# Widening a graph network's edge counts on two engines, into a ring of two pieces

## The diff under test

`counts` now holds two pieces (14 blocks of 512 instead of 8). ScalarE widens only the first unit of each piece (4 blocks) and VectorE the second (3 blocks), each with a semaphore of its own; a unit waits for the one four units before it instead of two. VectorE does this in each step between making the next selection and adding the step's sums. The source and destination indices are kept in 16 bits, `pre_n` shares the memory of `gate_r`, and `cols_i` lies in the early room.

```diff
+RING_UNITS = 2 * len(UNITS)
...
-        src_all = sb("src_all", [P, TILE_COLS], I32)
-        dst_rel = sb("dst_rel", [P, TILE_COLS])
-        cols_i = sb("cols_i", [P, TILE_WINDOW], I32)
+        src_all = sb("src_all", [P, TILE_COLS], I16)
+        dst_rel = sb("dst_rel", [P, TILE_COLS], BF16)
...
-        pre_n = sb("pre_n", [P, CHUNK])
...
+        pre_n = gate_r
...
-        counts = sb("counts", [P, len(UNITS), UNIT_BLOCKS, CHUNK], F32R)
+        counts = sb("counts", [P, 2, PIECE, CHUNK], F32R)
...
+        def unit_of(p, u):
+
+            a, e = UNITS[u]
+            return (raw[:, p % 2, :, a * QUARTER:e * QUARTER].rearrange("p q (k d) -> p k q d", d=QUARTER),
+                    counts[:, p % 2, a:e, :].rearrange("p k (q d) -> p k q d", d=QUARTER))
...
-                wait(sp, expanded, (i + k.strips) * STRIP_UNITS + (p - 2) * len(UNITS) + len(UNITS))
+                for u in range(len(UNITS)):
+                    wait(sp, expanded[u], (i + k.strips) * PIECES + (p - 1))
...
                 def expand(i, p):
 
-                    for u, (a, e) in enumerate(UNITS):
-                        unit = k.unit(i, p, u)
-                        act.wait_ge(raw_loaded[p % 2], k.pieces_loaded(i, p))
-                        wait(act, unit_used, unit - 1)
-                        act.sem_inc(turns[1], 1)
-                        of = raw[:, p % 2, :, a * QUARTER:e * QUARTER].rearrange("p q (k d) -> p k q d", d=QUARTER)
-                        to = counts[:, u, 0:e - a, :].rearrange("p k (q d) -> p k q d", d=QUARTER)
-                        nc.scalar.activation(to, of, ACT.Copy).then_inc(expanded, 1)
+                    act.wait_ge(raw_loaded[p % 2], k.pieces_loaded(i, p))
+                    wait(act, unit_used, k.unit(i, p, 0) - (RING_UNITS - 1))
+                    act.sem_inc(turns[1], 1)
+                    of, to = unit_of(p, 0)
+                    nc.scalar.activation(to, of, ACT.Copy).then_inc(expanded[0], 1)
...
+                def expand(i, p):
+
+                    dve.wait_ge(raw_loaded[p % 2], k.pieces_loaded(i, p))
+                    wait(dve, unit_used, k.unit(i, p, 1) - (RING_UNITS - 1))
+                    dve.sem_inc(turns[4], 1)
+                    of, to = unit_of(p, 1)
+                    ops.tensor_copy(to, of).then_inc(expanded[1], 1)
...
                         select_next(k, c, s, STEPS)
+                        if has_dense or s > 0:
+                            for p in STEP_PIECES[s]:
+                                expand(i, p)
...
-                        pe.wait_ge(expanded, k.unit(i, p, u) + 1)
+                        pe.wait_ge(expanded[u], k.piece(i, p) + 1)
```

More of the change, by code:

```diff
@@ L11 @@
 U8 = mybir.dt.uint8
+I16 = mybir.dt.int16
 I32 = mybir.dt.int32
@@ L56 @@
 UNITS = ((0, 4), (4, 7))
-UNIT_BLOCKS = 4
 STEP_PIECES = ((0, 1), (2,), (3, 4), (5, 6), (7, 8), (9,), (10, 11), (12, 13))
@@ L288, in gnn @@
         t_in = limits_i.bitcast(F32)
-        assert taken[0] <= BLOCKS * 2 * H + len(UNITS) * UNIT_BLOCKS * CHUNK
+        assert taken[0] <= BLOCKS * 2 * H + 2 * PIECE * CHUNK
         dst_i = carve(TILE_COLS, I32)
+        src_i = carve(TILE_COLS, I32)
+        cols_i = carve(TILE_WINDOW, I32)
         base_f = carve(TILE_COLS)
@@ L335, in gnn @@
         src_staged = sem("src_staged")
-        turns = [sem(f"{name}_turns") for name in ("pool", "act", "pe", "sp")]
+        turns = [sem(f"{name}_turns") for name in ("pool", "act", "pe", "sp", "dve")]
         gathered = [sem(f"gathered{i}") for i in range(SLOTS)]
@@ L357, in gnn @@
         raw_loaded = [sem("raw_loaded0"), sem("raw_loaded1")]
-        expanded = sem("expanded")
+        expanded = [sem("expanded_act"), sem("expanded_dve")]
         unit_used = sem("unit_used")
@@ L632, in _ @@
             const(nc.gpsimd.iota(base_i, pattern=[[TILE_NODES, TILE_COLS]], base=-MARGIN, channel_multiplier=0))
-            const(nc.gpsimd.iota(cols_i[:, :], pattern=[[1, TILE_WINDOW]], base=0, channel_multiplier=0))
+            const(nc.gpsimd.iota(cols_i, pattern=[[1, TILE_WINDOW]], base=0, channel_multiplier=0))
             const(nc.gpsimd.iota(h_old[0][:, 0:KEYS].bitcast(I32), pattern=[[1, KEYS]], base=1, channel_multiplier=0))
@@ L724, in _ @@
         def _(act):
-            for to, of in ((src_all[:, :], src), (w[:, :], weights), (b[:, :], biases), (b2_row, dec_b2)):
+            for to, of in ((src_i, src), (w[:, :], weights), (b[:, :], biases), (b2_row, dec_b2)):
                 act.dma_start(to, of).then_inc(loaded, 16)
@@ L968, in _ @@
             done(ops.tensor_copy(limit, limit_i))
-            done(ops.tensor_copy(cols_f[:, :], cols_i[:, :]))
+            done(ops.tensor_copy(cols_f[:, :], cols_i))
             done(ops.tensor_copy(dump, dump_i))
@@ L1032, in _ @@
             dve.wait_ge(loaded, 16 * N_LOADS)
+            done(ops.tensor_copy(src_all[:, :], src_i))
             done(ops.tensor_tensor(b_rz[:, :], b[:, B_IH:B_IH + 2], b[:, B_HH:B_HH + 2], ALU.add))
@@ L1271, in dense @@
                 select_next(k, c0 - 1, STEPS - 1, STEPS)
+                for p in STEP_PIECES[0]:
+                    expand(0, p)
                 add_first_dense(k, c0)
@@ L1534, in sum_piece @@
                             for half in range(2):
-                                last = mm(strip_ps[:, :], parts[:, block, half, :], counts[:, u, at, :],
+                                last = mm(strip_ps[:, :], parts[:, block, half, :], counts[:, p % 2, a + at, :],
                                           start=(block == 0 and half == 0), stop=(block == BLOCKS - 1 and half == 1))
@@ L1633, in _ @@
             choose(pe, general, gathering, dense)
-ROOM = (BLOCKS * 2 * H + len(UNITS) * UNIT_BLOCKS * CHUNK + 2 * PIECE * CHUNK // 4 + SLOTS * GT * 2 * H + 2 * GT * TILE_WINDOW)
+ROOM = (BLOCKS * 2 * H + 2 * PIECE * CHUNK + 2 * PIECE * CHUNK // 4 + SLOTS * GT * 2 * H + 2 * GT * TILE_WINDOW)
 def kernel(x, src, dst, L0_gnn_enc_w1, L0_gnn_enc_b1, L0_gnn_enc_w2, L0_gnn_enc_b2, L0_gnn_conv_w, L0_gnn_gru_wih,
```

## The program it belongs to

```python
def step(h, w):
    m = h @ w
    agg = segment_sum(m[src], dst, num_segments=n_nodes)
    gi = agg @ gru_wih.T + gru_bih
    gh = h @ gru_whh.T + gru_bhh
    ir, iz, i_n = split(gi, 3, axis=1)
    hr, hz, h_n = split(gh, 3, axis=1)
    r, z = sigmoid(ir + hr), sigmoid(iz + hz)
    n = tanh(i_n + r * h_n)
    return (1.0 - z) * n + z * h
h = scan(step, h, conv_w)          # 5 layers
```

## The kernel as it stood

| | before |
|---|---|
| time, median of 3 | 6745.54 us |
| the profiled execution: time, span | 6738.5 us, 6736.8 us |
| GpSimd busy | 4921.8 us (73%) |
| TensorE busy | 5292.5 us (79%) |
| ScalarE busy | 3379.8 us (50%) |
| VectorE busy | 2318.0 us (34%) |
| chain that ended last | POOL 59%, issue 19%, PE 12%, DMA 5%, ACT 2%, DVE 2% |

### Its profile

The page is one execution under the profiler, slowest core; times in us unless marked ns, Lnnn a source line. Parts: engine busy times, 40 slices in busy tenths (PEclk is TensorE's granted clock), DMA queues, the critical chain, the costliest instruction groups (busy, mean ns, idle before and its releaser), DMA issues.

```text
span 6736.8 us, 88638 instructions
## 1 busy us (share of the span) xinstructions
PE 5292.5 (79%) x23613; PEld 3834.3 (57%) x23613; DVE 2318.0 (34%) x6331; ACT 3379.8 (50%) x3607; POOL 4921.8 (73%) x4817
## 2 busy tenths in 40 slices
PE   3576766666666669988878989887988887898988
PEld 2343434343344457766656767665766665666666
DVE  6455555554555412222222222222222222222223
ACT  1333333333333336666535666654666653666665
POOL 1577777777777667777767777776777776777776
PEclk9656565666655679999989999998999998999999
DMA  4444444444444466666766666676666666666665
GB/s 135 137 149 140 145 148 148 146 148 144 148 148 144 150 203 204 201 199 200 210 217 188 201 200 201 200 240 184 202 197 200 200 205 220 189 195 195 195 195 160
DMA packets 773280, 1217.69 MB, mean 181 GB/s; under 512 B 95969, under 2 KB 579298, under 8 KB 767042
## 3 DMA queue, kind: packets, MB, share of 16 engines
q0 software_dynamic: 230160, 628.54, 31.5%
q1 hardware_dynamic: 542592, 586.17, 27.9%
q10 hardware_dynamic: 434, 1.81, 0.1%
HBM read 1036.30 MB, written 179.83 MB: 181 GB/s over the span
## 4 chain that ended last, share of the span: by engine, by line
POOL 59%; issue 19%; PE 12%; DMA 5%; ACT 2%; DVE 2%; SPq 1%; POOLq 0%; DVEq 0%; ACTq 0%
POOL messages L669 58%; PE strip_ps L1535 4%; PE agg_ps L1437 4%; DMA messages<-table,src_stage 3%; ACT counts L849 1%; DMA table<-table_stage 1%; PE table_ps L1380 0%; SPq L490 0%; DMA h_old<-states 0%; SPq L427 0%; PE r_ps L1453 0%; PE z_ps L1453 0%; PE table_ps L1476 0%; PE r_ps L1457 0%; PE z_ps L1457 0%
## 5 line engine op out<-in xcount | busy, mean ns | idle before, releaser
L669 POOL DMA_INDIRECT messages<-table,src_stage x4775 | 4891.2, 1024 | 1750.3 <-issue 1437.0
L849 ACT ACTIVATE counts<-raw 128x2048 fp32r<-128x2048 uint8 x1344 | 2208.5, 1690 | 1040.8 <-PE strip_ps L1535 918.8
L1535 PE MATMUL strip_ps<-counts,parts 128*128 128x512 f32 x9408 | 2438.3, 411 | 267.2 <-ACT counts L849 247.0
L1535 PEld LDWEIGHTS strip_ps<-counts,parts 128*128 128x128 f32 x9408 | 1779.1, 193 | 841.6 <-issue 491.8
L1437 PE MATMUL agg_ps<-selection,messages 128*128 128x136 f32 x9550 | 1480.3, 319 | 776.2 <-DMA messages<-table,src_stage 773.2
L1437 PEld LDWEIGHTS agg_ps<-selection,messages 128*128 128x128 f32 x9550 | 1425.5, 233 | 914.1 <-issue 641.7
L1117 DVE TENSOR_TENSOR running<-running,agg_ps 128x128 f32<-128x128 f32 x519 | 149.3, 288 | 3285.4 <-PE agg_ps L1437 3284.2
L811 ACT ACTIVATE room<-dec_ps 128x392 uint8<-128x392 f32 x768 | 381.7, 497 | 956.3 <-PE dec_ps L1490 936.7
L1078 DVE TENSOR_TENSOR selection<-cols_f,dst_stage 128x1088 fp32r<-128x1088 f32 x600 | 768.1, 1280 | 8.3
L1190 DVE TENSOR_SCALAR room<-room 128x392 bf16<-128x392 f16 x1536 | 500.6, 326 | 225.9 <-PE strip_ps L1490 225.9
L1490 PE MATMUL dec_ps<-room 128*128 128x392 bf16 x768 | 360.4, 469 | 216.2 <-ACT room L811 216.2
(11 more groups left out here) (147 smaller groups left out, 2453.8 us busy)
## 6 DMA issues: line engine op xcount, KB each, us to landing
raw<-adjacency SPq DMA_DIRECT2D x672, 448.0 KB, 3.8
messages<-table,src_stage POOLq DMA_INDIRECT x4775
adjacency<-room SPq DMA_DIRECT2D x48, 1568.0 KB, 6.2
table<-table_stage SPq DMA_DIRECT2D x120, 512.0 KB, 4.9
parts<-table SPq DMA_DIRECT2D x28, 1792.0 KB, 12.1
states<-h_new SPq DMA_DIRECT2D x120, 256.0 KB
h_old<-states SPq DMA_DIRECT2D x120, 256.0 KB, 4.7
table_stage<-in_x SPq DMA_DIRECT2D x24, 256.0 KB
```

The costliest lines, as they stand in the source:

```text
L669: nc.gpsimd.indirect_dma_start(messages[:, slot, t, :, :].rearrange("p i f -> p (i f)").bitcast(F32), None, table[k.layer % 2], bass.Indir ...
L849: nc.scalar.activation(to, of, ACT.Copy).then_inc(expanded, 1)
L1535: last = mm(strip_ps[:, :], parts[:, block, half, :], counts[:, u, at, :], start=(block == 0 and half == 0), stop=(block == BLOCKS - 1 and ...
```

## On the chip

The kernel needs nearly the same time, 0.25% more.

The kernel after takes 6756.45 us (median of 42 runs), the kernel before 6740.29 us in as many: ratio 1.0025, 95% interval 1.0019 to 1.003. The change costs 16 us. The profiled execution of the kernel after took 6744.61 us, 12 us under the median of its runs; its span is 6742.9 us, that of the kernel before 6736.8 us. So one trace does not carry the whole difference.

The account below looks back on a forecast made before the run. The prediction took GpSimd's issuing of gathers to bound every dense layer. It summed 6745 + 120 (gathers held by VectorE's copies) - 20 (layer boundaries) = 6845 us, and predicted 6840 us, range 6705 to 6930.

Parts of the forecast that it names:

- the direction: Whole kernel: slower than before; chances 0.55 for slower by over 0.3%, 0.18 within 0.3%, 0.27 faster by over 0.3%.
- the one term that made the forecast slower: GpSimd's gathers: 672 VectorE copies of 1536 elements added by the change hold them, costing 120 us.
- the dense layers are bound by GpSimd: Dense layers: GpSimd's issuing of gathers is the bound; of 850.9 us idle only 5.8 us waits for TensorE.
- TensorE's freed wait for counts turns into a wait for messages: TensorE, 3000 to 6400 us: its 194.1 us of waiting for counts, once removed, mostly become waits for messages.
- the casts take 0.95 us and hold gathers, 120 us: VectorE's 672 added copies hold GpSimd's gathers: 243 us in all, half taken because eight of fourteen follow a selection.
- the term 0.95 x 0.95 / 2.5: GpSimd, a gather every 1.25 us: a random VectorE copy costs 0.36 us of hold, 243 us in all.
- The strongest other side: VectorE's casts take 1.75 us, hold no gathers and leave the gain at layer boundaries: 6725 us, chance 4 in 10.
- the layers' ends give 20 us: Layer boundaries, where GpSimd has run dry: each layer's last strip ends about 5 us earlier, four times, saving 20 us.

## Review

### Why the prediction was wrong

Predicted were 6840 us (6705 to 6930; its own sum gives 6845), slower by about 100 us; measured were 6756.45 us, slower by 16. The size was six times too large. That the direction was right is luck: the one term that made the forecast slower measured next to nothing, and what did cost time stood nowhere in it.

**The main cause of the measured outcome.** GpSimd's chain of 4775 gathers bounds the kernel, and a gather that starts while VectorE makes a selection (one operation of 1.28 us with two sources in SBUF, the on-chip memory) waits for its end: 0.95 us becomes up to 2 us (2.03 us in the earlier trace rows, 1.94 us above). The two-piece ring costs 14 of the 16 us, and it costs them only as long as selections hold gathers. With the ring alone, all widening left to ScalarE, the kernel took 6755.74 us, 1.0021 of before: the loss is the ring's, not VectorE's. With every selection made by eight one-source operations, which hold next to nothing, the kernel before took 6444.96 us, the ring with ScalarE alone 6444.45 us and the whole change 6437.84 us: the loss is gone when the holds are. The 16-bit indices alone (0.9991) and the larger tile alone (0.9993) cost nothing, and with the ring's memory split so that the other tiles kept their places the loss stayed (1.0019).

How the ring comes to lose by the holds is in part argued: it changes when TensorE finishes its sums, so when the selections start, and they then fall on more gathers' starts. The traces of the whole change show that, the one trace of the ring alone does so only in part.

**That the dense layers are bound by GpSimd: right.** It waited 5.8 us for TensorE from 3000 to 6400 us before and 8.2 us after.

**That TensorE's freed wait for counts turns into a wait for messages: right.** 194.1 to 56.3 us of the one, 212.6 to 321.6 us of the other.

**That the casts take 0.95 us and hold gathers, 120 us: wrong, the step that failed.** No run shows the term 0.95 x 0.95 / 2.5, nor the cast of 0.95 us in it: that was the author's estimate, from the plain copy of 448 elements (0.472 us, where the line gives 0.62) carried over to a cast of bytes in three blocks. The runs show a cast of 1.751 us for 1536 elements, on the line, and next to no hold. Of the 1014 gathers that started under one of its 672 casts none took more than 0.04 us above the usual 0.946 us, and all of them together lost about 0.5 us. The term was too large by nearly all of its 120 us. The fast copy of 448 elements did hold gathers: the 30 that started with 0.2 to 0.3 us of it left lost 0.125 us each, over all traces. The rate was the error, and the hold went with it. A cast of the same length is fast elsewhere in this kernel, beside a two-source operation of that length on the line. VectorE's groups by shape of the kernel before, 20 to 60 us:

```profile
L990 DVE TENSOR_TENSOR room<-room 128x1536 f32<-128x1536 f32 x1 | 1.8, 1760 | 0.0
...
L989 DVE CAST room<-room 128x1536 f32<-128x1536 int32 x1 | 1.0, 961 | 8.0 <-DMA room<-in_dst_rows,room 8.0
```

The cast reads one run of 32-bit integers in 0.961 us, not bytes in three blocks of four quarters; which of the two differences counts was not tried.

**The strongest other side, casts of 1.75 us that hold nothing and leave the boundaries' gain alone, 6725 us, 4 in 10: right on the casts (1.751 us, about 0.5 us of holds), 31 us too low.** It took the selections' holds as fixed. In two traces with the ring and VectorE's casts the dense selections held 185.9 and 220.1 us (the second in an execution 22 us above its kernel's median), in three without the ring 166.0 to 170.9 us. The change shows best behind the operation that writes the low half of the table: the 87 selections there held 25.4 to 30.5 us without the ring and 52.8 and 58.3 us with it. Before, 44 of the 87 had the next gather's start at least 1 us away (46 with the indices alone, 37 with the larger tile); with the ring alone 24, and with the whole change 12. With 72 selections made by one-source operations, 63 of these 87 among them, the kernel after fell by 47 us and the kernel with the indices alone by 13 us.

**That the layers' ends give 20 us: right in kind, too large.** The prediction let each layer's last sum end 5 us earlier, four times. The waits at three boundaries and the tail add up to 115.8 us before and 106.6 us after, 9 us; even that is not firm, since they were 110.7 us with the indices alone and 115.5 us with the ring alone. At the third boundary the chain of waits of the kernel after, 5597 to 5632 us, shows a reason (start, duration, what; SPq is SyncE's issuing, L493 of a load of bytes, L435 of the state's store):

```profile
5597.53 1.91 ACT counts L855
5599.45 3.96 DMA raw<-adjacency
...
5603.59 1.93 ACT counts L855
5605.52 3.96 SPq L493
...
5613.97 6.97 SPq L435
...
5620.99 11.10 DMA h_old<-states
```

The ring of widened counts has two pieces now, but that of the bytes still has two as well: a load of bytes waits for ScalarE, ScalarE for the load, and the state's store and reload (18 us), on which the last chunks hang, stand behind them in SyncE's order. So TensorE's time saved earlier does not get through. ScalarE's waits for bytes, 225.4 us from 3000 to 6400 us, are of the same kind.

**What stays open.** The one trace of the ring with ScalarE alone does not show its 14 us as longer dense holds: they are 157.9 us in all, under the 170.8 us of before, though those behind the table's low half rise from 29.3 to 35.5 us. That it loses through them rests on the times with one-source selections, four runs of each kernel. That the selections behind the table's low half bear the loss is supported by the two kernels with only 72 selections changed, whose intervals (0.9931 to 0.9958 with the ring, 0.9954 to 0.998 without) still touch. Why just these start later against GpSimd's beat was not traced step by step.

### What to carry to other kernels

Before freeing an engine, look whether the bounding engine ever waits for it: GpSimd waited for TensorE 5.8 us in 3400, so freeing 138 us of TensorE could only become another wait. Where one engine holds another by long operations, every change of order is a draw on how their beats meet, and can cost more than its own saving; take away the hold first (here 295 us by eight one-source operations of 1.68 us together in place of one two-source operation of 1.28 us), and then judge the change. Take the rate of an operation from a row with the same types and shape of pattern (1536 elements took 0.961 us as one run of integers and 1.751 us as bytes in three blocks), and put the other rate into the forecast as a case of its own.

### What the runs showed of the hardware that was not expected

Whether a VectorE operation held an indirect gather went in these traces with what it reads and at which rate, not with how long it is or how busy VectorE is. Over all traces, a gather that started with 0.2 to 0.3 us of the operation left lost 0.115 us under a selection with two sources in SBUF (689 gathers) and 0.125 us under the fast copy of 448 elements (30), but 0.005 us under a selection of 136 elements with one source (1768) and nothing under the 1.75 us cast (178). The operation that writes the table's low half (0.69 us for 512 elements) also has two sources, but one of them in PSUM, where TensorE writes: 348 gathers started with over 0.15 us of it left and lost nothing. The whole change with selections made by one-source operations has VectorE busy for 58% of its span (3747.2 us) and is 300 us faster than the kernel before with 34% (2318.0 us). Why the one kind holds a gather and the other does not, no run shows.

TensorE's granted clock, given as a mean share of full speed, is lower with the ring: 0.92 against 0.94 from 3400 to 4480 us. TensorE waits less for counts with it (56.3 against 194.1 us from 3000 to 6400 us); whether that is why, no run shows. Windows of the kernel before, then after (columns: window, length, busy us and instructions of PE, PEld, DVE, ACT, POOL, then TensorE's clock, DMA share, GB/s):

```profile
3400.00:4480.00 1080.00, 935.01 (x4424) 723.12 (x4422) 274.07 (x515) 621.14 (x447) 808.05 (x797) 0.94 0.67 202
```

```profile
3400.00:4480.00 1080.00, 946.23 (x4430) 739.32 (x4430) 559.31 (x682) 383.39 (x280) 813.38 (x799) 0.92 0.67 202
```

Over the whole span it is 0.837 before and 0.822 after, 0.847 and 0.831 with one-source selections. In the second pair the kernel with the lower clock was not the slower, so the clock does not explain the loss.
